# The folded triangle of groups 0 to 2: copies on ScalarE in place of DMAs

## The edit

For groups 0 to 2 the 16 copies into `z` are taken from SyncE's DMA queue and written into ScalarE's program, four in each of the steps 4 to 7 since the end of the group, behind whatever else ScalarE has in that step. Each copies 32 partitions x 256 elements (2 x 4 x 32). `merge` waits on one semaphore for the last of them; the copies wait for the group's `gram` and, from group 2 on, for the `merge` that last read the same `z`. The wait of `gram_copy` on the DMAs that read `gram` becomes one on `linear_ready`, since the copies are ahead of it in ScalarE's own order.

```diff
-            def stack(g, samples):
-
-                sp.wait_ge(gram_ready, g * QUARTERS + samples.stop // SLOTS)
-                wait_if_any(sp, f_done, g - 1)
-                for a in range(4):
-                    for r in range(4):
-                        sp.dma_start(z[g % 2][PR * r:PR * r + PR, :, a, :, samples], folded(g, a, r, samples)).then_inc(stacked[g % 2], 16)
-
-            for g in range(NG - 1):
-                stack(g, slice(0, NB))
...
-                wait_if_any(act, stacked[g % 2], STACKING * (g // 2))
+                wait_if_any(act, linear_ready, g - 1)
...
+            def stack(g, a):
+
+                if a == 0:
+                    act.wait_ge(gram_ready, QUARTERS * (g + 1))
+                    wait_if_any(act, merged, g - 1)
+                for r in range(4):
+                    i = act.activation(z[g % 2][PR * r:PR * r + PR, :, a, :, :], folded(g, a, r, slice(0, NB)), ACT.Copy)
+                if a == 3:
+                    i.then_inc(stacked, 1)
+
             def last_layers(g, since):
 
                 if since == 3:
                     x_sums_copy(g)
+                if 4 <= since < 8:
+                    stack(g, since - 4)
...
                 if since == 8:
-                    dve.wait_ge(stacked[g % 2], STACKING * (g // 2 + 1))
+                    dve.wait_ge(stacked, g + 1)
                     merge(g)
```

More of the change, by code:

```diff
@@ L88, in gram_entry @@
     return None if i == c else (i, c) if i > c else (PR - 1 - i, PR - 1 - c)
-STACKING = 16 * 4 * 4
 ACT_PARTS = [(1, 1), (1, 2), (1, 3), (3, 2), (3, 3)]
@@ L289, in dlrm_tower @@
         znorm_ready = sem("znorm_ready")
-        stacked = [sem(f"stacked{i}") for i in range(2)]
+        stacked = sem("stacked")
         late_stacked = sem("late_stacked")
```

## What the kernel has to compute

```python
e = jnp.stack([tbl_0[ids[:, 0]], ..., tbl_25[ids[:, 25]]], axis=1)     # 512 x 26 x 64
x = layer_norm(dense_t @ Wd.T, gd, bd)                                 # 512 x 128
y = layer_norm(jnp.einsum('bnd,ed->bne', e, Ws), gs, bs)
y = jnp.einsum('bne,pn->bep', y, Wsi)                                  # 26 items to 32
y = jnp.swapaxes(layer_norm(y, gsi, bsi), 1, 2)
T = jnp.concatenate([x[:, None, :], y], axis=1)                        # 33 items
Z = jnp.einsum('bnd,bmd->bnm', T, T)
Zflat = Z[:, TRIL_I, TRIL_J]                                           # 528 products
z = layer_norm(Zflat @ Wl.T, gl, bl)[:, :384]
h = jnp.maximum(jnp.concatenate([z, dense_t], axis=1) @ W_top1 + b_top1, 0.0)
h = jnp.maximum(h @ W_top2 + b_top2, 0.0)
return h @ W_top3
```

## The kernel as it stood

| what | value |
|---|---|
| median of three runs | 246.9 us (246.73 to 247.49) |
| the profiled execution | 244.53 us, span 242.7 us |
| TensorE busy | 173.7 us (72%) |
| VectorE busy | 121.3 us (50%) |
| GpSimd busy | 107.0 us (44%) |
| ScalarE busy | 77.2 us (32%), 222 instructions |
| chain that ended last, by engine | PE 42%, ACT 15%, issue 13%, DVE 12% |
| DMA issues `z<-gram` | 48, 32.0 KB each |
| granted TensorE clock, mean | 0.845 of full speed |

### Profiler output for the unedited kernel

One profiled execution on the slowest core, in us unless ns is written; L12 is line 12 of the kernel. 1 busy time (PEld: TensorE's weight loads), 2 busy tenths in 40 slices (PEclk: granted clock), 3 DMA queues, 4 the chain that ended last, 5 costly groups with the idle time before them and its releaser, 6 DMA issues.

```text
span 242.7 us, 3361 instructions
## 1 busy us (share of the span) xinstructions
PE 173.7 (72%) x1221; PEld 119.7 (49%) x1221; DVE 121.3 (50%) x326; ACT 77.2 (32%) x222; POOL 107.0 (44%) x139
## 2 busy tenths in 40 slices
PE   0736504779596859596599756698597796988965
PEld 0725202544365525443378624355495763567654
DVE  2834221784667265746550566246712857456310
ACT  2131011442422331432332515023523352254142
POOL 3778774734656655616660564166614000341000
PEclk9975865799957575999959999599779797999999
DMA  6592110100010122000100210010102100000000
GB/s 199 167 370 88 27 28 14 28 14 18 22 26 16 27 67 55 22 11 22 26 16 21 67 50 11 11 24 16 22 8 55 49 5 3 0 4 0 0 0 3
DMA packets 9730, 9.78 MB, mean 40 GB/s; under 512 B 3665, under 2 KB 7377, under 8 KB 9458
## 3 DMA queue, kind: packets, MB, share of 16 engines
q1 hardware_dynamic: 5954, 5.18, 6.8%
q0 software_dynamic: 3328, 3.41, 6.4%
q10 hardware_dynamic: 432, 0.97, 1.2%
HBM read 7.98 MB, written 0.00 MB: 33 GB/s over the span
## 4 chain that ended last, share of the span: by engine, by line
PE 42%; ACT 15%; issue 13%; DVE 12%; another core or an unknown queue 10%; DMA 3%; POOL 3%; ACTq 0%
PE pz L460 8%; PE pf L476 6%; PE pf L495 6%; PE tu L408 5%; PE py L445 4%; ACT ysq L661 3%; POOL emb L360 3%; PE pc L424 3%; DVE y_ms L910 3%; DVE T L919 2%; ACT embT L646 2%; DMA emb<-tables_dram,rows_at 2%; PE pf L505 2%; ACT gram L672 2%
## 5 line engine op out<-in xcount | busy, mean ns | idle before, releaser
L360 POOL DMA_INDIRECT emb<-tables_dram,rows_at x104 | 99.0, 951 | 80.5 <-PE tu L400 47.7
L408 PE MATMUL tu<-mbd,embT 128*128 128x128 f32 x104 | 23.2, 357 | 28.3 <-ACT embT L646 23.9
L890 DVE TENSOR_TENSOR prod<-tu,emb 128x256 f32<-128x256 f32 x26 | 11.0, 422 | 58.0 <-PE tu L408 44.8
L460 PE MATMUL pz<-T 128*64 128x67 f32 x512 | 25.9, 252 | 15.0 <-DVE T L919 9.3
L460 PEld LDWEIGHTS pz<-T 128*64 128x64 f32 x512 | 21.1, 158 | 29.0 <-issue 16.1
L408 PEld LDWEIGHTS tu<-mbd,embT 128*128 128x128 f32 x104 | 17.2, 235 | 35.8 <-ACT embT L646 31.0
L424 PE MATMUL pc<-wbd,emb 128*128 128x192 f32 (+4 forms) x128 | 32.2, 354 | 2.3 <-issue 2.2
L910 DVE TENSOR_REDUCE y_ms<-ysq 128x16 f32<-128x512 f32 x32 | 20.4, 680 | 25.1 <-ACT ysq L661 24.7
L424 PEld LDWEIGHTS pc<-wbd,emb 128*128 128x128 f32 x128 | 22.0, 220 | 10.2 <-issue 7.5
L651 ACT ACTIVATE u_sd<-u_ms 128x4 f32<-128x4 f32 x26 | 5.3, 205 | 58.5 <-issue 30.0
L661 ACT ACTIVATE ysq<-py 128x512 f32<-128x512 f32 x32 | 17.3, 592 | 12.1 <-PE py L445 9.9
(11 more groups left out here) (140 smaller groups left out, 213.5 us busy)
## 6 DMA issues: line engine op xcount, KB each, us to landing
emb<-tables_dram,rows_at POOLq DMA_INDIRECT x104
z<-gram SPq DMA_DIRECT2D x48, 32.0 KB
w<-w_dram SPq DMA_DIRECT2D x1, 1280.0 KB
wl<-wl_dram SPq DMA_DIRECT2D x1, 1024.0 KB
denseT<-denseT_dram ACTq DMA_DIRECT2D x1, 512.0 KB, 6.0
w<-w_dram SPq DMA_DIRECT2D x1, 512.0 KB
comb_w<-comb_w_dram ACTq DMA_DIRECT2D x1, 311.0 KB, 3.1
sel<-sel_dram SPq DMA_DIRECT2D x1, 240.0 KB
```

Of the source, the lines that this page charges most:

```text
L360: pool.indirect_dma_start(emb[:, 2 * pair + half, :], None, t["tables"], bass.IndirectOffsetOnAxis(ap=rows_at[:, 2 * g + half, j:j + 1], a ...
L408: mm = pe.matmul(TU[i % NTU][:, QUAD + P * half:QUAD + P * half + P], embT[:, i % 2, P * half:P * half + P], mbd[:, :], start=True, stop=True)
L460: mm = pe.matmul(PZ[2 * PR * h:2 * PR * h + 2 * PR, ITEMS * b:ITEMS * (b + 1)], of[:, 0:2 * PR], of, start=True, stop=True)
```

## Forecast, written ahead of the run

The prediction took a relay between in-order engines to bound the kernel. About 4 us for group 0, 2.5 us for group 1 and 4 us for group 2 summed to about 10 us more: 256.9 us, range 251 to 262 us.

## Measured

Slower: a run takes 4.9% more time than it did.

The kernel with the change took a median of 261.2 us (257.3 to 264.4, ten runs), the kernel before 246.8 us (245.2 to 247.6, ten runs) beside it. Executions of the changed kernel spread by 3%, so every ratio here is taken from those within 1.5% of the fastest of their kernel: 1.049, 95% interval 1.044 to 1.054. On 246.8 us that is 258.9 us, 12.0 us more; the two medians lie 14.4 us apart.

A forecast was written before the change was run, and what follows sets the result against it.

The forecast's parts named there:

- The relay: Whole kernel: TensorE waits for ScalarE's embT, VectorE for TensorE's product, ScalarE for VectorE's sums; no single engine bounds it.
- The price of a copy: On ScalarE: 0.4 us for one added copy, 1.6 us for four, 19 us for all 48.
- Group 0: The four sets of four copies in group 0 were to add about 4 us.
- the first: Group 0's first four copies push embT by some 1.6 us; VectorE reaches its product late, so about 0.5 us remains.
- the third: Group 0's third four copies stand directly ahead of embT, for which TensorE already sits idle: about 1.7 us.
- the fourth: Group 0's last four copies stand ahead of y_sd, which opens the normalisation: about 1.7 us.
- Group 1: Copies in group 1: even and odd steps are exchanged, which should hide more, leaving about 2.5 us.
- Group 2: Copies in group 2: taken to be like group 0, about 4 us.
- The clock as a whole: On TensorE: longer idle time may lower the granted clock and add to the loss; no size given.
- No later wait takes the delay back: Across the groups: no later wait on a fixed date recovers the delay, so the groups' costs sum to about 10 us.
- Nothing on the path is saved: Removing the 48 DMAs saves nothing: they cost the chain nothing, as merge starts behind VectorE's own work without idle time.
- The way to the other side: Copies fall wholly into ScalarE's waits, gathers land sooner and free TensorE, ending at about 245 us; chance of faster 0.05.

## Review

### Why the prediction was right, and where its steps were off

The prediction gave 256.9 us, 10 us more than before, in a range of 251 to 262 us, for a relay between engines that each work in order. Measured were 261.2 us in the median, 14.4 us more than before, and 12.0 us more by the ratio, 1.049. The relay and the direction held; the sum came out near in part by luck, since its terms missed both ways.

**The main cause, that the place of the copies on ScalarE and not their amount makes the loss, is shown.** With the change, most of the 48 copies (19.8 us) stand ahead of instructions for which TensorE or VectorE waits, `embT` and `y_sd` above all, and the kernel took 1.049 of the time of before. The same 48 copies, moved ahead of points where ScalarE itself waits (`u_sd`, `gram`, `ysq`), took 0.988 (0.982 to 0.993), and 1.001 (0.996 to 1.006) with the 48 DMAs running beside them. With only the first two of a group's four sets on ScalarE the ratio was 1.007, with only the last two 1.034.

**The price of a copy** was estimated at 0.4 us and measured at 413 ns.

**Group 0** was forecast at about 4 us and measured at 3.2 us (VectorE's product `prod` from 1.39 us earlier than before to 1.80 us later). By set, read at the next `prod`:

- the first was to leave 0.5 us and left 0.8 us;
- the second was to cost nothing and the third, ahead of `embT`, 1.7 us; together they cost 1.7 us;
- the fourth, ahead of `y_sd`, was to cost 1.7 us and cost only 0.6 us. VectorE waited 1.56 us for `y_sd`, but it had waited 0.74 us before, and the idle time of 0.93 us that ScalarE had ahead of the `gram` before it was gone. The forecast took the full length of the copies for the delay.

**Group 1** was forecast at 2.5 us and measured at 3.2 us (2.57 to 5.75 us later).

**Group 2** was forecast at 4 us and measured at 7.0 us (4.31 to 11.34 us later): the step that failed is "group 2 is like group 0". The first set cost 2.1 us there (the next `pc` on TensorE 6.45 us later than before), as TensorE itself, and not only VectorE, stood waiting for the `embT` behind it, 4.50 us in place of 2.94 us; the rest is slower matmuls behind that wait. The third cost 2.0 us, behind it the clock took 1.5 us more, and the fourth cost 1.2 us. The timeline of the changed kernel, the first and third sets:

```profile
195.17 0.39 ACT L633 ACTIVATE embT<-tu 128x256 f32<-128x256 f32 x1
...
195.61 1.22 PE L395 MATMUL tu<-mbd,embT 128*128 128x128 f32 x4 [4.50 <-ACT embT L633]
...
202.49 1.69 ACT L709 ACTIVATE z<-gram 32x256 f32<-32x256 f32 x4
204.19 0.38 ACT L633 ACTIVATE embT<-tu 128x256 f32<-128x256 f32 x1
204.63 1.22 PE L395 MATMUL tu<-mbd,embT 128*128 128x128 f32 x4 [2.55 <-ACT embT L633]
...
206.18 1.92 PE L432 MATMUL py<-cs,wg 64*128 64x512 f32 x4
...
208.03 1.16 PE L447 MATMUL pz<-T 128*64 128x67 f32 x16
```

The same instructions in the timeline of the kernel before:

```profile
189.74 1.22 PE L408 MATMUL tu<-mbd,embT 128*128 128x128 f32 x4 [2.94 <-ACT embT L646]
...
196.06 0.71 PE L408 MATMUL tu<-mbd,embT 128*128 128x128 f32 x4 [0.57 <-ACT embT L646]
...
196.93 1.02 PE L445 MATMUL py<-cs,wg 64*128 64x512 f32 x4
197.88 0.69 PE L460 MATMUL pz<-T 128*64 128x67 f32 x16
```

At the third set TensorE waited 2.55 us for `embT` in place of 0.57 us, 2.0 us more, and then the same matmuls took 1.22, 1.92 and 1.16 us in place of 0.71, 1.02 and 0.69 us. The windows give the clock granted: the column ahead of the last two is PEclk, a share of full speed, after (204 to 211 us) and before (195.5 to 200 us).

```profile
204.00:211.00 7.00, 6.37 (x35) 3.81 (x36) 2.90 (x7) 3.56 (x10) 0.00 (x0) 0.53 0.01 2
```

```profile
195.50:200.00 4.50, 3.94 (x38) 2.67 (x38) 2.81 (x7) 1.97 (x6) 0.00 (x0) 1.00 0.00 0
```

After the longer idle time this stretch ran almost wholly at the lower of TensorE's two levels (1.2 GHz), before at the higher (2.4 GHz). The Trainium skill (TensorE: Matmul & The Clock Gate, "What's actually happening") has the two levels; the matmul times here agree, being 1.7 to 1.9 times as long at the lower one. From the start of this `embT` to the start of the next `ysq` it was 2.43 us before (195.61 to 198.04) and 3.95 us after (204.19 to 208.14), with no copy in between: 1.5 us more.

That these 1.5 us are the clock's, and not the copies', shows in the kernel with only the last two sets on ScalarE. There the third set stands at the same place and TensorE waited nearly as long, but the stretch ran at a clock of 1.00:

```profile
205.97 0.71 PE L409 MATMUL tu<-mbd,embT 128*128 128x128 f32 x4 [2.42 <-ACT embT L647]
...
206.84 1.02 PE L446 MATMUL py<-cs,wg 64*128 64x512 f32 x4
```

From that `embT` (205.53) to the next `ysq` (207.95) it was 2.42 us, as in the kernel before. So a longer wait alone does not settle whether the clock falls; what did settle it is not shown.

**The clock as a whole** was named in the prediction as a possible extra, and given no time. The profiled execution does not show a lower mean (0.866 after, 0.845 before), but it was the fastest of the changed kernel: over its twelve executions the median of the granted clock was 0.816, over 19 of the kernel before 0.845. What that costs over the whole kernel no run isolates.

**"No later wait takes the delay back"** did not hold to the letter: between group 1's and group 2's copies, with no copy running, the delay fell from 5.75 to 4.31 us.

**"Nothing on the path is saved" by taking the DMAs away** is not confirmed. With neither DMAs nor copies (`merge` read zeros) the ratio was 0.982 (0.966 to 0.998), and with the DMAs put back beside the moved copies 1.001 in place of 0.988, which speaks for a saving; doubling the DMAs of the kernel before gave 0.999 (0.994 to 1.004), which speaks against one. If there is a saving of 1 to 2%, the copies as the change placed them cost 2.5 to 5 us beyond the 12 us measured.

**The way to the other side**, that the copies fall wholly into ScalarE's waits, the gathers land sooner and the kernel ends at about 245 us, did not happen with the places of the change. The kernel with moved sets took 244.5 us, but nothing shows that the gathers had a part in it: in the trace of the kernel before, no wait of TensorE behind 22 us names a gather, and the first of the DMAs taken away starts at 83.3 us.

### What to carry to other kernels

In this kernel, whose engines hand work to each other in order, an engine that is a third busy had no room at just any point: copies placed directly ahead of an instruction for which another engine waits cost about their length or a part of it, once with a lower clock on top, and the same copies ahead of points where the engine itself waits cost nothing that the runs resolve (1.001, 0.996 to 1.006, with the DMAs of before beside them). Read the brackets of the timeline for both kinds of points before placing work: 19.8 us of copies cost 4.9% in one order and nothing in another. And do not carry a price from one repetition to the next without looking at its own rows; groups with the same copies here cost 3.2, 3.2 and 7.0 us.

### What was not expected of the hardware

A delay can be followed by a second one: after TensorE had waited 2.55 us in place of 0.57 us, its next matmuls ran at a granted clock of 0.53 of full speed in place of 1.00, and added 1.5 us in which nothing new was done. It need not be: in a kernel with half of the copies a wait of 2.42 us at the same place was followed by a clock of 1.00. And 48 more SBUF-to-SBUF DMAs of 32.0 KB, doubling those of the kernel before, changed its time by nothing that the runs resolve (0.999, 0.994 to 1.004).
